# Running-count steps of VectorE placed between other operations, and the scores' linear word added on TensorE

## What was changed

VectorE no longer runs the cells of a half back to back (`chain`). `open_cells` waits for the counts, and `add_cell` adds one cell after a wait for the cell before it. The second half's three cells of the step before (second attention only) stand before the scores, after the scores, and after the first softmax operation of the step; then comes `open_cells` for the first half of this step, whose cells, and the fourth in the first attention, stand between the operations of `windows_max`, before `gaps`, or between weighing and splitting. In the second attention the score's third operation, the addition of the linear word, is gone; when TensorE turns the scores of a window, it first writes the turned linear words with one more matmul, and the scores are added on top.

```diff
--- before.py
+++ after.py
@@ -1459,7 +1459,7 @@
                                         lanes = slice(q * DE, (q + 1) * DE)
                                         first(v.tensor_copy(wide_we[lanes, s, g, t * H:(t + 1) * H], we_4[lanes, :]))
 
-                        def windows_max(w, p, use):
+                        def windows_max(w, p, use, cell):
 
                             step = serial(dve, soft_a, w * KA)
                             dve.wait_ge(turned, w + 1)
@@ -1470,8 +1470,11 @@
                                 step(v.tensor_tensor(held[0:R, :], held[0:R, :], tab(MASK), ALU.add))
                             else:
                                 step(v.tensor_tensor(held[0:R, :], ST[0:R, :], tab(MASK), ALU.add))
+                            cell(0)
                             step(v.tensor_tensor_scan(fwd[0:R, :], tab(BREAK_F), held[0:R, :], -BIG, ALU.add, ALU.max))
+                            cell(1)
                             step(v.tensor_tensor_scan(bwd[0:R, ::-1], tab(BREAK_B)[:, ::-1], held[0:R, ::-1], -BIG, ALU.add, ALU.max))
+                            cell(2)
                             step(v.tensor_tensor(top_m[0:R, :], fwd[0:R, :], bwd[0:R, :], ALU.max))
 
                         def carries(w):
@@ -1558,18 +1561,22 @@
                             v.tensor_tensor(parts[:, q % 2, 2, :, :], left[:, q % 2, :, :], parts[:, q % 2, 1, :, :], ALU.subtract
                                             ).then_inc(low_made, 1)
 
-                        def chain(i, j, half):
+                        def open_cells(i, j, half):
 
                             J, r = i * 8 + j, j % 2
                             dve.wait_ge(counted, J * n_halves + half + 1)
                             if half == 0 and not (isinstance(i, int) and J < 2):
                                 dve.wait_ge(stored[r], (i * 4 + j // 2) * (16 * BBODY))
-                            for q in HALVES[half]:
-                                before_it = runs[:, r, q - 1, :] if q else runs[:, 1 - r, BBODY - 1, :]
-                                v.scalar_tensor_tensor(
-                                    runs[:, r, q, :], before_it, same[:, bass.ds(J * BBODY + (count_from + q), 1)],
-                                    counts_p[:, q - HALVES[half][0], :], ALU.mult, ALU.add).then_inc(chained, 1)
-                                dve.wait_ge(chained, J * BBODY + (q + 1))
+
+                        def add_cell(i, j, q):
+
+                            J, r = i * 8 + j, j % 2
+                            if not (isinstance(J, int) and J == 0 and q == 0):
+                                dve.wait_ge(chained, J * BBODY + q)
+                            before_it = runs[:, r, q - 1, :] if q else runs[:, 1 - r, BBODY - 1, :]
+                            v.scalar_tensor_tensor(
+                                runs[:, r, q, :], before_it, same[:, bass.ds(J * BBODY + (count_from + q), 1)],
+                                counts_p[:, q - HALVES[q >= len(HALVES[0])][0], :], ALU.mult, ALU.add).then_inc(chained, 1)
 
                         def score_of(i, j):
 
@@ -1593,38 +1600,67 @@
                                         hot_b[:, j % 2, q, :, :], lane_b[:],
                                         block_loc[:, q, bass.ds(J * BT + 2 * count_from, BT)].unsqueeze(1).to_broadcast([P, P, BT]),
                                         ALU.is_equal).then_inc(hot_b_made, 1)
+                            last = (i, j - 1) if j else (i - 1, 7)
                             if n_halves == 2 and has_last(i, j):
-                                chain(*((i, j - 1) if j else (i - 1, 7)), 1)
+                                open_cells(*last, 1)
+                                add_cell(*last, HALVES[1][0])
                             if w is not None and s == 2:
                                 rescale(w)
                             if has_last(i, j):
-                                score_of(*((i, j - 1) if j else (i - 1, 7)))
-                            if w is not None:
+                                score_of(*last)
+                            if n_halves == 2 and has_last(i, j):
+                                add_cell(*last, HALVES[1][1])
+
+                            def cell(q):
+
+                                if live(i) and q in HALVES[0]:
+                                    add_cell(i, j, q)
+                            if w is None:
+                                if n_halves == 2 and has_last(i, j):
+                                    add_cell(*last, HALVES[1][2])
+                                open_cells(i, j, 0)
+                                for q in HALVES[0]:
+                                    cell(q)
+                            else:
                                 slot = 4 - j // 4 * 4
-                                if s == 0:
-                                    if not (isinstance(w, int) and w == 0):
-                                        flush(w - 1)
-                                    windows_max(w, p, i + j // 4)
+                                if s == 0 and not (isinstance(w, int) and w == 0):
+                                    flush(w - 1)
                                 elif s == 1:
                                     carries(w)
+                                elif s == 2:
+                                    weigh(w, 0, slot)
+                                elif s == 3:
+                                    weigh(w, 2, slot + 2)
+                                if n_halves == 2 and has_last(i, j):
+                                    add_cell(*last, HALVES[1][2])
+                                if live(i):
+                                    open_cells(i, j, 0)
+                                if s == 0:
+                                    windows_max(w, p, i + j // 4, cell)
+                                elif s == 1:
+                                    cell(0)
+                                    cell(1)
+                                    cell(2)
                                     gaps(w, p)
                                 elif s == 2:
-                                    weigh(w, 0, slot)
+                                    cell(0)
                                     weigh(w, 1, slot + 1)
+                                    cell(1)
                                     split(w, 0)
+                                    cell(2)
                                     split(w, 1)
                                     lowest_part(w, 0)
                                     lowest_part(w, 1)
                                 else:
-                                    weigh(w, 2, slot + 2)
+                                    cell(0)
                                     weigh(w, 3, slot + 3)
-                            if live(i):
-                                chain(i, j, 0)
-                            if w is not None and s == 3:
-                                split(w, 2)
-                                split(w, 3)
-                                lowest_part(w, 2)
-                                lowest_part(w, 3)
+                                    cell(1)
+                                    split(w, 2)
+                                    cell(2)
+                                    split(w, 3)
+                                    lowest_part(w, 2)
+                                    lowest_part(w, 3)
+                                cell(3)
                         run(dve, step)
                         dve.wait_ge(chained, STEPS * BBODY)
                         last = serial(dve, own)
@@ -1705,7 +1741,10 @@
                             pe.wait_ge(scored, (w * 4 + 4) * score_steps)
                             if not ef and not (isinstance(w, int) and w == 0):
                                 pe.wait_ge(weighed, w * (4 * KM))
-                            nc.tensor.matmul(ST[0:R, :], S[:, p, :], eye[:], start=not ef, stop=True).then_inc(turned, 1)
+                            if not ef:
+                                linear = rows[:, 4 * p:4 * p + 4, :, cols - 1].rearrange("p s t -> p (s t)")
+                                nc.tensor.matmul(ST[0:R, :], linear, ident[:], start=True, stop=False)
+                            nc.tensor.matmul(ST[0:R, :], S[:, p, :], eye[:], start=False, stop=True).then_inc(turned, 1)
 
                         def chunk_rows(w):
                             pe.wait_ge(soft_a, w * KA + KA)
@@ -2041,8 +2080,7 @@
                 step(v.scalar_tensor_tensor(product[:], picked, 0.0, att_r[:].unsqueeze(1).to_broadcast([P, TB, D]),
                                             ALU.max, ALU.mult))
                 step(v.tensor_reduce(to, product[:], AX.X, ALU.add))
-                step(v.tensor_tensor(to, to, rows[:, :, D + 1], ALU.add))
-            attend(1, nodes_dram["xl"], D + 2, 0, D + 2, near, gat, 3, False, None, (BFIRST * STEPS, BSECOND), acc)
```

(1 more changed line is left out.)

## What the kernel has to compute

```python
# second layer (four heads)
scores = einsum('ehd,ehd->eh', Q[tgt], K[src]) / sqrt(D_H)
scores = (scores + edge_features @ We.T + be) * exp(log_temp)
mx = segment_max(scores, tgt); ex = exp(scores - mx[tgt])
attn = ex / (segment_sum(ex, tgt)[tgt] + 1e-10)
out = segment_sum(V[src] * attn[:, :, None], tgt)
# third layer (one head, self loops added)
e = leaky_relu(x_l[src] + x_r[dst], 0.2) @ att
alpha = softmax of e over the edges of one dst
out = segment_sum(alpha[:, None] * x_l[src], dst) + bias
# fourth layer
agg = segment_sum(x[col], row); deg = clip(segment_sum(1, row), 1)
out = (agg / deg + x) @ W + b
```

## Where the time went without the edit

| what | before |
| --- | --- |
| time, median of 3 runs | 4716.68 us (4715.70 to 4717.43) |
| profiled execution's own time / its span | 4710.04 us / 4708.2 us |
| busy in the span: VectorE, TensorE, GpSimd, ScalarE | 2658.5, 2463.1, 2676.7, 647.1 us |
| running-count cells on VectorE (L1569) | 1040 operations, 360.2 us busy, 346 ns each |
| of them in the second attention | 624 operations, 215.9 us busy, 125.5 us idle before them |
| third score operation, second attention (L2044) | 104 operations, 18.5 us busy, 178 ns each |
| turning the scores, second attention (L1708), in one window | 0.41 us |
| granted TensorE clock, 3500 to 4500 us | 0.69 of full speed |

### One profiled run, no edit

The page is one execution under the profiler, slowest core; times in us unless marked ns, Lnnn a source line. Parts: engine busy times, 40 slices in busy tenths (PEclk is TensorE's granted clock), DMA queues, the critical chain, the costliest instruction groups (busy, mean ns, idle before and its releaser), DMA issues. The chain is left out here.

```text
span 4708.2 us, 76246 instructions
## 1 busy us (share of the span) xinstructions
PE 2463.1 (52%) x19059; PEld 1759.4 (37%) x19112; DVE 2658.5 (56%) x5319; ACT 647.1 (14%) x1473; POOL 2676.7 (57%) x2730
## 2 busy tenths in 40 slices
PE   0023333333314642566666666447667666665798
PEld 0023333333313541444544455324444444443232
DVE  8641111112116875677777777648787777777101
ACT  0001111111103430111111111101111111111000
POOL 0037777777763530777777777147767767773000
PEclk9955555555555555566666666556766666676899
DMA  0133334434314531555555555034434444442754
GB/s 22 37 114 127 127 125 127 125 120 130 127 49 84 108 56 47 156 146 147 143 144 146 147 144 148 18 69 109 107 101 104 105 102 107 102 106 62 290 174 163
DMA packets 532995, 537.42 MB, mean 114 GB/s; under 512 B 213791, under 2 KB 370325, under 8 KB 532619
## 3 DMA queue, kind: packets, MB, share of 16 engines
q1 hardware_dynamic: 243738, 289.81, 20.5%
q0 software_dynamic: 81072, 115.82, 11.6%
q10 hardware_dynamic: 208000, 130.01, 9.0%
HBM read 377.41 MB, written 159.59 MB: 114 GB/s over the span
## 5 line engine op out<-in xcount | busy, mean ns | idle before, releaser
L1381 POOL DMA_INDIRECT rows<-nodes_xl,id_slot x832 | 857.8, 1031 | 477.8 <-issue 239.3
L638 POOL DMA_INDIRECT msg_by_src<-message,place_slot x832 | 832.8, 1001 | 343.7 <-issue 252.8
L1381 POOL DMA_INDIRECT rows<-nodes_kv,id_slot x832 | 825.2, 992 | 334.0 <-issue 242.9
L599 PE MATMUL picked<-X,hotT 128*128 x1664 | 374.6, 423 | 674.5 <-issue 390.7
L1700 PE MATMUL counts_p<-hot_blocks 128*128 128x128 bf16 x2080 | 539.4, 412 | 286.0 <-DVE running_counts L1569 243.6
L599 PEld LDWEIGHTS picked<-X,hotT 128*128 128x128 f32 x1664 | 360.7, 331 | 688.3 <-issue 688.3
L560 DVE TENSOR_TENSOR message<-picked,w_dst 128x512 f32<-128x512 f32 x104 | 71.9, 692 | 846.6 <-ACT message L612 838.1
L1741 PE MATMUL sums<-parts,hot 128*128 128x68 bf16 (+1 forms) x4992 | 325.4, 251 | 301.8 <-DVE parts L1558 301.8
L1569 DVE SCALAR_TENSOR_TENSOR running_counts<-running_counts,same_block,counts_p 128x128 f32<-128x128 f32 x1040 | 360.2, 346 | 191.5 <-PE counts_p L1700 54.1
L1700 PEld LDWEIGHTS counts_p<-hot_blocks 128*128 128x128 bf16 x2080 | 278.1, 148 | 451.7 <-DVE running_counts L1569 266.6
L1741 PEld LDWEIGHTS sums<-parts,hot 128*128 128x128 bf16 x4992 | 311.9, 168 | 351.0 <-issue 351.0
(11 more groups left out here) (348 smaller groups left out, 3622.5 us busy)
## 6 DMA issues: line engine op xcount, KB each, us to landing
adjacency<-running_counts ACTq DMA_DIRECT2D x1040, 64.0 KB
loc_all<-loc_by_cell SPq DMA_DIRECT2D x104, 512.0 KB
hotT<-hotT_by_step SPq DMA_DIRECT2D x208, 256.0 KB
hot<-hot_by_step SPq DMA_DIRECT2D x208, 256.0 KB, 3.0
blocks<-adjacency SPq DMA_DIRECT2D x40, 1280.0 KB
hot_by_step<-hot ACTq DMA_DIRECT2D x104, 256.0 KB, 2.0
hotT_by_step<-hotT ACTq DMA_DIRECT2D x104, 256.0 KB, 2.2
rows<-msg_by_src SPq DMA_DIRECT2D x312, 68.0 KB
```

Of the source, the lines that this page charges most:

```text
L599: ins = nc.tensor.matmul(picked[:, s, 2 * q + g, :], hotT[:, s, 2 * q + g, :], X[:, bass.ds(n, 1), :].rearrange("p a c -> p (a c)"), start ...
L638: pool.indirect_dma_start(out=msg_dram, out_offset=bass.IndirectOffsetOnAxis(ap=ids[:, s, t:t + 1], axis=0), in_=rows[:, s, t, :], in_offs ...
L1381: pool.indirect_dma_start(out=rows[:, j, t, :], out_offset=None, in_=table, in_offset=bass.IndirectOffsetOnAxis(ap=ids[:, j, t:t + 1], axis=0)
```

## Expected

It took VectorE to bound the second attention and GpSimd's gathers the first. +58 us for the second and -18 us for the first gave 4757 us, range 4705 to 4810.

## Timing with the edit

Change in run time: +2.2%.

The changed kernel takes 4818.86 us (median; 4815.04 to 4821.44) against 4716.83 us (4713.9 to 4721.33) for the kernel before, timed beside it. The ratio is 1.0216, 95% interval 1.0204 to 1.0227: 102 us slower. The profiled execution spans 4817.9 us.

What follows compares the result with a forecast made beforehand.

Steps and rivals of the forecast that it cites:

- The price of one round: Second attention, six count matmuls after the sixth cell: VectorE waits about 1.6 us in each of 104 steps, 165 us.
- The forecast's sum by steps: Second attention, four steps of a window added up: 46.6 us in place of 45.1, +40 us in all.
- The turn: Second attention, windows' first step: turning the scores takes one matmul more, 0.8 us x 26, 20 us.
- the wait behind the scatter: Second attention, after a window's third step: fewer cells cover scatter and counts; the 0.91 us wait grows about 1.4 us.
- The carries' wait: Second attention: of the 1.55 us wait for the carries, some 30 us in all go away, as three cells stand there.
- the third score operation's 22 us: Second attention: VectorE's third score operation goes away, 104 x about 0.2 us, 22 us.
- The waits of cells for the cell before: Second attention: running-count steps' waits of 0.15 us, about 35 us saved, and some 20 us more at the groups' edges.
- the forecast's terms for savings: Second attention: score operation 22 us, waits between cells 35 us, groups' edges 20 us, carries 30 us.
- its terms for costs: Second attention: count rounds 165 us, turn 20 us, and the scatter wait's growth of about 1.4 us per window.
- Added up by kind: Second attention, savings and costs added by kind of wait instead of by step: up to +100 us.
- The first attention: GpSimd's gathers bound it, so only 20 us can be won there; the forecast took -18 us.
- The rival named for the other side: First attention gives back 20 us and more, count waits mostly overlap existing waits: about 4690 us; faster had chance 0.15.

## Looking back

### Why the prediction was right in direction and wrong in size

**The main cause.** VectorE sets the pace of the second attention, where 84 of the 102 us lie. The change put the sixth cell of the step before, whose end TensorE needs to start the next six count matmuls, right ahead of VectorE's wait for just those matmuls. One such round costs VectorE about 2 us and comes 104 times; nothing covers it any more. VectorE's wait for counts rose from 49 to 233 us, and the wait at the turn, which stands behind the same round, from 7 to 71 us. Moving this one cell up by one operation, behind the cell before it, brought the kernel from a ratio of 1.0216 to 0.9981 of the kernel before; moving all three second-half cells ahead of the scores brought it to 0.9902. The more work stands between the cell and the wait, the less is lost, in three steps: 1269.0, 1163.1, 1124.4 us for the second attention. Another 14 us came in the first attention, whose gathers got longer.

**The bottleneck and the direction: right.** The forecast named this round of TensorE as what the new order exposes, and a slower kernel as the result, with a chance of 0.73. The sum was short: +40 us forecast, +102 us measured. Of the 62 us between them, 26 us lie in the second attention (+58 forecast, +84 measured) and 32 us in the first (-18 forecast, +14 measured).

**The price of one round: too low. This is the step that failed in the second attention.** It was taken as the matmuls' own 1.59 us, rounded to 1.6. The handoffs on both sides belong to it: 0.06 us from the cell's end to the first matmul, and 0.35 us from the last matmul to the next cell, so 2.00 us of idle time. Times 104 that is some 40 us. The forecast's sum by steps had a window grow by 1.5 us (45.1 to 46.6), and it grew by 3.2 us (45.6 to 48.8, from 1184.6 / 26 and 1269.0 / 26); four rounds at 0.4 us are 1.6 us, about what that sum lacks. Why 0.35 us lie between the last matmul and the cell isn't settled. The end of a matmul is modelled in these rows, so where the matmuls stop and the handoff begins is rough, while the 2.00 us are VectorE's own idle time. The cell's operand address is worked out by register instructions of 57 ns each in VectorE's queue, which may account for part of it. The Trainium skill, Perfetto Trace Analysis, section "Per-instruction lifecycle: what the profiler-reported window actually captures", states that semaphore waits and propagation lie outside the window shown for an instruction. By that rule a sum of durations leaves out the handoffs, and the trace agrees (1.59 us of matmuls, 2.00 us of wait).

**The turn and the wait behind the scatter: about right.** In a window's first step the forecast made 2.4 us of idle time, 1.6 for the round of counts and 0.8 for the turn with its extra matmul; 2.70 us were measured, again short by a handoff. The wait behind the scatter was to grow by 1.4 us, and went from 0.91 to 2.35 us.

**The savings: right in kind, larger in sum.** The carries' wait went from 30.4 us to 1.1 us in all; the third score operation's 22 us left VectorE. Yet putting the linear word back on VectorE moved the kernel only to 1.0226 (1.0209 to 1.0243), no measurable difference: the wait at the turn fell by 11 us (70.8 to 59.5) and that for counts by 6.5 us (233.1 to 226.6), which left 7 us of the 22 in this attention's length (1269.0 to 1275.8 us), within what the intervals leave open. The waits of cells for the cell before were to save 35 us and 20 at the edges. Idle time in front of cells, other than for counts, went only from 76 to 53 us, because a cell behind an operation that VectorE waits for itself (`serial`) starts 0.23 to 0.25 us after it, where the next operation of that kind starts after 0.04 us. Much of the wait had only changed its place. Another 18 us of waiting in front of the rescaling are gone, since it no longer follows three cells.

Taken together, VectorE's busy time in this attention fell from 922 to 861 us, and its idle time outside the waits for counts and at the turn fell from 207 to 105 us: 163 us saved, where the forecast's terms for savings come to 107 us (22, 35, 20 and 30). How much of it comes from which cell isn't taken apart. The two waits rose by 248 us, where its terms for costs come to 221 us (165, 20 and 36). The difference of 248 and 163 is the 84 us measured, but for rounding. Added up by kind, the forecast's own terms give +114 us (it wrote "up to +100"). That this lies nearer 84 than the sum by steps does is partly luck, as costs and savings were both too low; the +58 us that it took stands between the two sums and rests on neither.

**The first attention: wrong sign. This is the other step that failed.** It was to give back 18 us, since GpSimd's gathers set its pace with 20 us to spare. It took 14 us more. The bound itself was read rightly: VectorE's order became shorter, and all of that turned into waiting for gathered rows.

```profile
DVE score_a L2022 <- DMA rows<-nodes_kv,id_slot: 162.3, 87, 5.7
```

Before, this wait was 21.8 us. What the forecast took as fixed was the gather's duration: 992 ns before, 1020 ns after, 23 us over 832 gathers. With the old order put back in this attention alone it was 989 ns, the attention took 1067.5 us in place of 1079.9 us, and the kernel went from a ratio of 1.0216 to 1.0183. That the new order lengthens the gathers is shown by this; the last section says what in it may do so.

**The rival named for the other side** was that the first attention gives back its 20 us and more, and that the count waits overlap with waits that were there anyway. The first half failed as said. The second held in one step of a window alone, where the wait of 1.55 us for the carries went under the round of counts (1.89 us) and the cells behind it. With the sixth cell moved up by one operation, two of four steps cover the round of counts.

### What to carry to other kernels

When an engine both releases a buffer and waits for what another engine makes in it, the release and the wait are a pair: put the release as early as its data allow and the wait as late, and count the work between them against the other engine's whole round with both handoffs (2.00 us here, not the 1.59 us of its matmuls). Spreading operations to hide their own small waits of 0.15 us must not push the last of them up against that wait: so placed it cost 2%, and with the second half's cells kept together ahead of the scores the rest of the same change won 1% on the kernel before. Where another engine sets the pace, a shorter order of the first can still change how their operations overlap, so the pacing engine's mean duration has to be read again after the change.

### What the runs showed of the hardware

GpSimd's gathers take longer while VectorE runs operations that read two tiles of SBUF, and how much longer depends on how the two fall together. Worked out from the traces for the first attention, from the first to the last start of `picked`; "overlap" means with one of VectorE's compare, split or subtract operations (`hot_blocks`, `left`, `parts`), which read two tiles of SBUF each:

| kernel | no overlap | overlap |
| --- | --- | --- |
| before | 499 gathers, mean 951 ns | 323 gathers, mean 1056 ns |
| changed | 539 gathers, mean 948 ns | 276 gathers, mean 1162 ns |
| old order back in this attention | 495 gathers, mean 953 ns | 327 gathers, mean 1044 ns |

Fewer gathers overlap after the change, but each of them pays twice as much: 105 ns over the others before, 214 ns after. Operations of VectorE that read one tile from SBUF and one from PSUM leave a gather as it is: the gathers that overlap the weighing (`mixed`) and none of the three above take 944 ns before (73 of them) and 943 ns after (80). Nor is every long gather explained: of those over 1000 ns, 28 of 194 before and 22 of 216 after overlap none of the three.

After the change VectorE waits for the gathers in most steps (87 waits in 104 steps) and so falls into step with them; the `hot_blocks` pair then begins ahead of a gather and runs into it. VectorE's and GpSimd's timeline of the changed kernel:

```profile
2504.55 0.97 POOL L1381 DMA_INDIRECT rows<-nodes_kv,id_slot  x1 [0.30 <-issue]
...
2505.20 1.29 DVE L1599 TENSOR_TENSOR hot_blocks<-lane_b,block_loc 128x1024 bf16<-128x1024 bf16 x2
2505.83 1.47 POOL L1381 DMA_INDIRECT rows<-nodes_kv,id_slot  x1 [0.30 <-issue]
...
2507.61 0.94 POOL L1381 DMA_INDIRECT rows<-nodes_kv,id_slot  x1 [0.30 <-issue]
```

The gather that starts under the pair takes 1.47 us, its neighbours 0.97 and 0.94. The Trainium skill, SBUF — State Buffer, section "SBUF: two separate sides", states that VectorE and GpSimd share a pair of ports as an exclusive lock, which an operation of VectorE with two SBUF inputs takes against a GpSimd operation that reads SBUF. A gather of this kernel takes its row numbers from a tile in SBUF. By that rule it waits for VectorE's operation to end, and the traces agree in that gathers under operations with two SBUF inputs are longer and those under `mixed` are not. That the lock is the cause, and that falling into step makes the overlap worse, is argued from these rows: no run moved VectorE's operations against the gathers without changing the cells' order.
